# TensorE spreads edge numbers from SBUF in place of broadcast DMAs, in five of six graph layers

## What was changed

The edges' numbers `rel_b`, made in the first stage and before only stored to HBM, stay in SBUF: group n lies in partition n % 128 of slot n // 128. A bf16 identity `unit` is made. In all layers but `conv`, TensorE multiplies `rel_b` with the column n % 128 of `unit`, repeated 128 times, so that each partition of PSUM gets the 256 numbers of group n: two groups fill one bank (`rel_ps`). It does so for the first pair before the first step, and for pair k after the read of group 2(k-1). ScalarE then makes `offT` for two groups with one activation that reads PSUM. The broadcast DMAs of these layers, and SyncE's waits for them, are gone. `conv` is as before.

```diff
-    rel_b = ph.sb("rel_b", [P, QK, GE], BF16)
+    rel_b = T.rel_b
...
+            v.tensor_copy(T.unit[:], T.ident[:])
...
-    rel_row = ph.sb("rel_row", [P, RB, RG, 2 * P], BF16)
+    if conv:
+        rel_row = ph.sb("rel_row", [P, RB, RG, 2 * P], BF16)
+    else:
+        rel_ps = ph.ps("rel_ps", [P, 2 * GE])
...
-    offT = ph.sb("offT", [P, 2, 2 * P], BF16)
+    offT = ph.sb("offT", [P, 2 if conv else 4, GE], BF16)
...
-                    if (BASE[ch] + g) % RG == 0:
+                    if conv and (BASE[ch] + g) % RG == 0:
                         numbers((BASE[ch] + g) // RG)
...
+            def spread(k):
+                mine = range(2 * k, min(2 * k + 2, NGR))
+                for n in mine:
+                    last = pe.matmul(rel_ps[:, n % 2 * GE:(n % 2 + 1) * GE], T.unit[:, n % P:n % P + 1].to_broadcast([P, P]),
+                                     T.rel_b[:, n // P, :], start=True, stop=True)
+                if mine:
+                    last.then_inc(s("spread"), 1)
...
                     last.then_inc(s("ex"), 1)
+                    if n % 2 == 0:
+                        spread(n // 2 + 1)
...
+            if not conv:
+                spread(0)
             steps(pe, step)
...
-                if n % RG == 0:
-                    a.wait_ge(s(f"rel_in{n // RG % RB}"), 16 * (n // RG // RB) + 16)
-                a.nop(nofuse=True)
-                a.activation(offT[:, n % 2, :], rel_row[:, n // RG % RB, n % RG, :], ACT.Abs, bias=T.pid[:],
-                             scale=-1.0).then_inc(s("offT"), 1)
+                if conv:
+                    if n % RG == 0:
+                        a.wait_ge(s(f"rel_in{n // RG % RB}"), 16 * (n // RG // RB) + 16)
+                    a.nop(nofuse=True)
+                    a.activation(offT[:, n % 2, :], rel_row[:, n // RG % RB, n % RG, :], ACT.Abs, bias=T.pid[:],
+                                 scale=-1.0).then_inc(s("offT"), 1)
+                elif n % 2 == 0:
+                    a.wait_ge(s("spread"), n // 2 + 1)
+                    a.nop(nofuse=True)
+                    k = min(2, NGR - n) * GE
+                    a.activation(offT[:, n % 4:n % 4 + 2, :].rearrange("p g e -> p (g e)")[:, 0:k], rel_ps[:, 0:k], ACT.Abs,
+                                 bias=T.pid[:], scale=-1.0).then_inc(s("offT"), 1)
...
-                    a.wait_ge(s("offT"), n + 1)
+                    a.wait_ge(s("offT"), n + 1 if conv else n // 2 + 1)
...
+    T.rel_b = c.sb("rel_b", [P, QK, GE], BF16)
+    T.unit = c.sb("unit", [P, P], BF16)
```

More of the change, by code:

```diff
@@ L518, in _ @@
                 sp.wait_ge(s("own_in"), 16 * NG)
-            for b in range(RB):
-                sp.wait_ge(s(f"rel_in{b}"), 16 * len(range(b, -(-NGR // RG), RB)))
             if conv:
+                for b in range(RB):
+                    sp.wait_ge(s(f"rel_in{b}"), 16 * len(range(b, -(-NGR // RG), RB)))
                 for b in range(SLOTS):
@@ L900, in one_hots @@
                 if reads:
-                    a.wait_ge(s("offT"), n + 1)
+                    a.wait_ge(s("offT"), n + 1 if conv else n // 2 + 1)
                     behind(a, s("ex"), (2 if conv else 1) * (n - OHB + 1))
                     a.nop(nofuse=True)
-                    a.activation(ohT[:, n % OHB].rearrange("p u e -> p (u e)"), offT[:, n % 2, :], ACT.Relu, bias=T.one[:],
+                    a.activation(ohT[:, n % OHB].rearrange("p u e -> p (u e)"), offT[:, n % (2 if conv else 4), :], ACT.Relu, bias=T.one[:],
                                  scale=-1.0).then_inc(s("ohT"), 1)
```

## The computation

```python
def gat_conv(x, src, dst, W, a_src, a_dst, b):
    xp = (x @ W).reshape(n, H, C)
    al_src = (xp * a_src).sum(-1)
    al_dst = (xp * a_dst).sum(-1)
    ...
    e = jax.nn.leaky_relu(al_src[s] + al_dst[d], NEG_SLOPE)
    m = jax.ops.segment_max(e, d, num_segments=n)
    p = jnp.exp(e - m[d])
    denom = jax.ops.segment_sum(p, d, num_segments=n)
    alpha = p / denom[d]
    out = jax.ops.segment_sum(alpha[:, :, None] * xp[s], d, num_segments=n)
    return out.reshape(n, H * C) + b
```

## Where the time went without the edit

| | before |
|---|---|
| time, median of 3 | 7583.8 us |
| time of the profiled execution | 7586.0 us |
| its span | 7584.2 us |
| PE (TensorE) busy | 4790.6 us (63%) |
| DVE (VectorE) busy | 4695.9 us (62%) |
| ACT (ScalarE) busy | 5301.6 us (70%) |
| POOL (GpSimd) busy | 5129.8 us (68%) |
| queue of the indirect gathers | 519.10 MB |
| queue of the other DMAs, broadcasts among them | 215.57 MB |
| broadcasts `rel_row` in the five layers without `conv` | 360, of 384 KB each |

### Its profile

One profiled execution on the slowest core, in us unless ns is written; L12 is line 12 of the kernel. 1 busy time (PEld: TensorE's weight loads), 2 busy tenths in 40 slices (PEclk: granted clock), 3 DMA queues, 4 the chain that ended last, 5 costly groups with the idle time before them and its releaser, 6 DMA issues. The chain is left out here.

```text
span 7584.2 us, 129247 instructions
## 1 busy us (share of the span) xinstructions
PE 4790.6 (63%) x21092; PEld 3642.6 (48%) x21092; DVE 4695.9 (62%) x15575; ACT 5301.6 (70%) x14790; POOL 5129.8 (68%) x5195
## 2 busy tenths in 40 slices
PE   5999997545555545555635554555767675666776
PEld 4555554434444434444434444544556564555555
DVE  5888886445555635555644444466777777566666
ACT  2888887367777657777757777755777774677776
POOL 3777773177777567777657777735777773777775
PEclk7999999777777867777865555566776767677776
DMA  3333332144444344444433333302333331444443
GB/s 78 91 91 88 87 87 51 40 131 132 131 134 131 108 130 133 132 134 132 132 81 83 81 83 81 81 13 54 77 77 76 77 77 54 133 132 132 134 132 96
DMA packets 428330, 744.55 MB, mean 98 GB/s; under 512 B 207789, under 2 KB 248114, under 8 KB 427440
## 3 DMA queue, kind: packets, MB, share of 16 engines
q0 software_dynamic: 205312, 519.10, 26.9%
q1 hardware_dynamic: 218976, 215.57, 9.7%
q10 hardware_dynamic: 3280, 1.64, 0.1%
HBM read 718.36 MB, written 17.56 MB: 97 GB/s over the span
## 5 line engine op out<-in xcount | busy, mean ns | idle before, releaser
L470 POOL DMA_INDIRECT gat_ring<-tab,gat_ixb x2562 | 2489.4, 972 | 870.1 <-issue 745.9
L812 PE MATMUL gat_sc_ps<-gat_ring,gat_oh 128*128 128x264 f32 (+1 forms) x5124 | 1636.1, 459 | 1446.0 <-DVE gat_ring L603 1278.7
L812 PEld LDWEIGHTS gat_sc_ps<-gat_ring,gat_oh 128*128 128x128 f32 x5124 | 1067.9, 251 | 1587.6 <-issue 1491.6
L904 ACT ACTIVATE gat_ohT<-gat_offT,one 128x256 bf16<-128x256 bf16 x1281 | 634.7, 495 | 841.2 <-issue 776.8
L470 POOL DMA_INDIRECT conv_ring<-tab,conv_ixb x854 | 811.7, 951 | 417.1 <-issue 271.0
L470 POOL DMA_INDIRECT dot_ring<-tab,dot_ixb x854 | 820.6, 961 | 370.9 <-issue 244.3
L470 POOL DMA_INDIRECT gatv_ring<-tab,gatv_ixb x854 | 867.6, 1016 | 273.2 <-issue 250.2
L890 ACT ACTIVATE gat_off<-iota,rel 128x128 bf16<-128x128 f32 x2562 | 867.5, 385 | 0.1
L646 DVE TENSOR_REDUCE gat_ex_sum<-gat_ex_ps 128x192 f32<-128x576 f32 (+1 forms) x114 | 81.8, 719 | 1189.0 <-SPq L479 1187.8
L603 DVE TENSOR_TENSOR gat_ring<-gat_ring,gat_p_sb 128x520 f32<-128x520 f32 (+1 forms) x1281 | 768.4, 600 | 3.9
L921 ACT ACTIVATE conv_msgs<-conv_ring,conv_p_sb 128x161 f32<-128x161 f32 x1708 | 589.8, 417 | 106.1 <-PE conv_sc_ps L812 96.5
(11 more groups left out here) (443 smaller groups left out, 10108.4 us busy)
## 6 DMA issues: line engine op xcount, KB each, us to landing
gat_rel_row<-d_rel SPq DMA_DIRECT2D x216, 384.0 KB, 3.6
gat_ring<-tab,gat_ixb POOLq DMA_INDIRECT x2562, 3.5
conv_rel_row<-d_rel SPq DMA_DIRECT2D x72, 384.0 KB
gatv_rel_row<-d_rel SPq DMA_DIRECT2D x72, 384.0 KB, 3.6
dot_rel_row<-d_rel SPq DMA_DIRECT2D x72, 384.0 KB
conv_ring<-tab,conv_ixb POOLq DMA_INDIRECT x854, 2.6
conv_ring<-in_attr SPq DMA_DIRECT2D x427, 32.0 KB, 2.0
gatv_ring<-tab,gatv_ixb POOLq DMA_INDIRECT x854, 2.5
```

The costliest lines, as they stand in the source:

```text
L470: gp.indirect_dma_start(out=ring[:, r, t, 0:width], out_offset=None, in_=table[:, :], in_offset=bass.IndirectOffsetOnAxis(ap=ixb[:, r, t:t ...
L812: last = pe.matmul(sc_ps[:, m % SCB, 0:F], oh[:, m % 4, u, :], rows, start=(u == 0), stop=(u == 1))
L904: a.activation(ohT[:, n % OHB].rearrange("p u e -> p (u e)"), offT[:, n % 2, :], ACT.Relu, bias=T.one[:], scale=-1.0).then_inc(s("ohT"), 1)
```

## On the chip

New time over old: 1.0033, so close to no change.

| | before | after |
|---|---|---|
| time, median of 11 each | 7578.99 us | 7602.51 us (7600.67 to 7615.38) |
| ratio | | 1.0033, 95% interval 1.0024 to 1.0042 |
| time of the profiled execution, its span | 7586.0 us, 7584.2 us | 7604.72 us, 7603.0 us |
| ACT busy | 5301.6 us | 5079.1 us |
| PE busy | 4790.6 us | 4882.7 us |

The change makes the kernel slower by 23.5 us, 0.33%, although ScalarE has 222.5 us less to do and 141.6 MB of traffic are gone.

The account below looks back on a forecast made before the run. The prediction took GpSimd's gathers to bound the edge layers. From 7584 us, plus 7 us for the layers' drains, less 5 us for shorter landings and the lighter offT, it forecast 7586 us, range 7558 to 7612.

Parts of the forecast that it names:

- GpSimd paces the edge layers: Edge layers: GpSimd sets the pace, in 800 us of gat0 busy 609.62 us with 183.7 us of its own issue gaps.
- ScalarE's and the broadcasts' savings: Edge layers: offT some 0.1 us less a group on ScalarE, which had room and waited for broadcasts only 8.5 us.
- none of this shortens a gather: Edge layers: the change leaves gather time as it is, 1.28 us for a gather in gat0, so gains nothing there.
- the same pace at 132 GB/s in two layers: dot and gat0: gathers keep the same pace at 132 GB/s, so traffic doesn't seem to set it.
- VectorE had room in busy time: gat0: VectorE stands 266.2 of 800 us until the last rows have landed, so it has room.
- The tie of ScalarE to TensorE: Drain of each GAT layer: ScalarE's wait for a matmul in every second group costs 0 to 6 us, 0 to 18 in all.
- The strongest way to the other side: All gathers: broadcasts slow them a little; 10 ns less on 4270 gathers, nothing lost in the drain, gives 7540 us.
- no change: Whole kernel: time within 0.2% of before, chance 0.57.
- slower: Whole kernel: time slower by over 0.2%, chance 0.23.

## Afterwards

### Why the time rose by a third of a per cent

The main cause: with the change, more of GpSimd's gathers in the GAT layers are held up by VectorE's weighting of messages (the message operation), which reads two inputs from SBUF. A gather that starts while it runs waits for its end. GpSimd sets the pace of the edge layers without slack, so each such wait is paid in full: the gathers of the GAT layers went from 972 to 986 ns, 36 us in 2562. With the operation's second input moved to PSUM the kernel before took 7517.7 us against 7578.24, and with the change in as well the gathers stayed at 946 ns. So this is the way by which the change costs.

What moved the message operations is, in gat0 and gat1, ScalarE's new wait for TensorE in every second group. With the wait alone, and nothing else of the change, the kernel took 7622.2 us against 7573.36, and the gathers of gat0 and gat1 28.3 and 26.7 us more; with the message operation's second input in PSUM the same wait added 5.9 us only, not 49. The change as a whole gave these layers +12.6 and +11.3 us only, so its other parts shift the moments too. With it 198 gathers in each of them meet a running message operation, where there were 110. In gat2, a third of the 36 us, it is different: gathers that start during a VectorE scan just ahead of a message operation, 33 where there were 3, are held to the end of the latter. The wait alone made gat2's gathers 12.8 us shorter and TensorE's added matmuls alone 9.7 us longer, so what shifts gat2 is open. ScalarE's one activation for two groups in place of two was not run by itself.

- That GpSimd paces the edge layers was right. After the change too it waits in gat0 for nothing but its own issue gap of 0.3 us, and the gathers' changes by layer, +12.6, +11.3, +12.1, -5.5 and -6.4 us, sum to 24.1 us. The medians differ by 23.5 us and the two profiled executions by 18.8.
- That ScalarE's and the broadcasts' savings would not show was nearly right: 222.5 us of ScalarE's busy time brought nothing. The broadcasts did have a small price: put back in gatv2, they took its gathers from 862.1 to 867.4 us.
- The step that failed was "none of this shortens a gather", with its silent half, that nothing lengthens one. I had argued from the traffic, the same pace at 132 GB/s in two layers, which shows nothing, since the traffic was the same in both. I never asked why the mean gather took 972 ns where most took 0.95 us. That gap, some 66 us over the three GAT layers, was taken by operations of VectorE with two SBUF inputs, and it depends on when VectorE works. VectorE had room in busy time, as I said, but not at the moments at which gathers start: an engine off the path held the one on it.
- The tie of ScalarE to TensorE, which I named as the risk, was the cause in gat0 and gat1, but by another way. I priced it in the drain of the layers, the work left when the last gather is done, at 0 to 18 us, and took 7 of them into the sum without saying why. The stretches after gat0 and gat1 did not move (95.2 and 95.8 us after gat0); the one after gat2 grew by 4.7 us, which by the few traces there are is a small price of the wait: without any such wait, and with three banks of sums or more, that stretch is 262.2 to 265.3 us long, with one 267.5 to 270.0. VectorE's burst on a chunk became 2.5 us longer, hidden under the gathers and harmless but for the moments at which the message operations now fall.
- The strongest way to the other side, faster gathers without the broadcasts, was true with about a quarter of its size: -12 us in gatv2 and dot, where I had put -43 on all layers. For gatv2 it is shown by putting the broadcasts back; for dot it is argued, since neither the wait alone (819.7 us) nor the matmuls alone (820.2) moved dot's gathers from their 820.6 us.
- The time, 7602.5 us, lay within my range of 7558 to 7612, and 16.5 us above my 7586; I had held "no change" to be more than twice as likely as "slower". That it lay within is luck. I had forecast 2 us more than before and 23.5 came; the range was wide enough for it through the drain, and the 24 us of gathers stood in the sum with nothing. Part of the nearness is that the median before came out at 7579.0 us, not at the 7583.8 that I started from.

Why it is a matter of phases: a GAT chunk is started by the landing of its last gather, so VectorE's burst of work with its message operations begins at a fixed moment of the gather rhythm and repeats in each chunk. In gat1 after the change, gathers of 1.4, 1.22 and 1.13 us return every 31 us. A shift of a few tenths of a us, the same in all chunks, is multiplied by 34 full chunks. This fits that the wait alone made gat0 28 us longer and gat2 13 us shorter, and that the change, with nearly the same wait, gave +12 in each; no run moved the phases by themselves. I see no way to tell the sign of such a change in a single layer without the phases.

What is left open: why fewer broadcasts shorten the gathers of gatv2. Its gathers of over 1.0 us fell from 123 to 89 and were 120 with the broadcasts back, so it may be phases again; no run shows it. Also open is how a gather that starts during VectorE's scan, before the message operation has begun, is held by the latter. After the change 43 gathers of the GAT layers start in such scans and take 1.57 us on average; with the weights in PSUM gathers that start in the same scans take 0.95 us. So the message operation holds them, though it comes second. Why this is unlike a gather that starts just ahead of a message operation without a scan, and takes 0.95 us, was not tried.

The Trainium skill, "SBUF — State Buffer", section "SBUF: two separate sides", says that VectorE and GpSimd share a pair of SBUF ports under an exclusive lock, which a VectorE operation with two SBUF inputs takes against a GpSimd operation that reads SBUF, and that whoever starts first keeps it. This case agrees on the gather's side: 1.4 us for a gather behind a message operation with two SBUF inputs, 0.95 us for one ahead of it, and 0.95 us behind the same operation with one input in PSUM. It differs on VectorE's side: by the page the operation that comes second is blocked too, but of the 840 message operations of gat0 and gat1 before the change 735 start while a gather runs, and none of the 840 takes longer than 0.70 us, nor does VectorE stand idle before them (3.9 us in all 1281). The gathers behind a scan, 1.58 us with the message operation begun 0.37 us after the gather, don't fit this rule either. The section also says that the DMA ports and the engines' ports can't contend; the broadcasts' small effect on gatv2's gathers doesn't contradict it, as its way isn't known.

### What to carry to other kernels

When GpSimd's indirect gathers set the pace, look at the spread of their durations, not at their mean alone: in these GAT layers the excess over the usual 0.95 us was what VectorE's operations with two SBUF inputs took from them. Try moving one of those inputs to PSUM (here 60.5 us) before anything that only relieves engines with room. And a new wait between two engines off the path isn't free if it shifts what a third one does: test the wait by itself.

### What the runs showed of the hardware that I had not expected

- A gather of 0.95 us that starts during a VectorE operation with two SBUF inputs takes up to 1.4 us behind one such operation; started 0.1 us before it, it is not delayed. Nor is the VectorE operation delayed when the gather starts first (at most 0.70 us in 840). VectorE's addition into `acc`, with one input in SBUF and one in PSUM, doesn't do this: some 600 gathers of the GAT layers that started during one took 0.95 us on average before the change.
- The message operation itself isn't slower with its weights in PSUM: median 693 ns with both inputs in SBUF, 689 ns with one in PSUM.
- The granted clock of gat0 rose from 0.77 to 0.86 of full speed with the change, and was 0.78 with its matmuls alone in place; all three are means over its two levels, 1.2 and 2.4 GHz. The layer got no faster from it, since TensorE isn't its limit.
